# Order of the own-message products and the next table's products in the first layer of a relational graph network

## The chip, the cores and the metric

One core of one Trainium2 chip. The time is device microseconds (us) of one execution; smaller is better. TensorE has a granted clock that the profile gives as a share of full speed: 1.00 is 2.4 GHz, 0.50 is 1.2 GHz.

## The reference, cut to what matters

There are N = 3125 nodes with D = 128 features, 103,125 edges that are sorted by their target node, R = 16 relation types and three layers. The last 3125 edges before sorting are self-edges, one for each node.

```python
for l in range(3):
    ht = einsum('nd,rdo->nro', h, W_rel[l])          # a table: 16 rows per node
    h_rel = segment_sum(ht[src, etype], dst) + h @ W_loop[l] + b_rel[l]
    z = (h @ W_gat[l]).reshape(n, 4, 32)
    el, er = (z * attn_l[l]).sum(-1), (z * attn_r[l]).sum(-1)
    e = leaky_relu(el[src] + er[dst], 0.2)
    alpha = softmax of e over the edges of each dst
    h_gat = segment_sum(alpha * z[src], dst) + b_gat[l]
    hc = concat([h_rel, h_gat]) @ W_fuse + b_fuse
    if l == 0:
        hc = hc * sigmoid(concat([hc, mean(edge_weight)]) @ W_gate + b_gate)
    h = relu(hc)
out = layernorm(x + h)
```

## The kernel before, in words

**Tables and tiles.** For each layer there is a table in HBM with one row of 260 values for each pair of node and relation: 128 of the message, and 132 of z with its logits. The nodes are ranked by degree, most edges first, and cut into 25 tiles of 128 nodes, one node to a partition; tile 0 holds half as many nodes, each on two partitions. For a tile, GpSimd gathers the rows of the edges, one indirect DMA for the k-th edge of all 128 nodes (`fetch`, L620). The number of gathers of a tile falls with its number.

**Groups.** A tile's gathers come in groups: H (16, into `meta_nat`), M1 and M2 (16 each, into `late`), and the rest as T (into `scratch`). Here a tile has two or three groups: H, M1 and T in tiles 1 to 11, H and M1 in tiles 12 and 13, H and T in tile 0 and from tile 14 on. VectorE's `group` (L1465 to L1493) takes one group after the other: logits, maximum, sum of the messages (L1483); then it waits for the exp of ScalarE (`group`, L845), multiplies z by the weights (L1489) and sums (L1493), which frees the group's buffer for GpSimd's next gathers.

**The self-edges** are mostly not gathered. Each tile's own messages are computed in its place: TensorE makes the 16 products of its nodes into PSUM, ScalarE copies each to `self_rows` times a mask of the own edge's type (`own_messages`, L819, 16 operations), and TensorE sums the 16 with the loop product (`own`, L953 and L955) into PSUM, which ScalarE copies to `meta` (`own_sum`, L826). In the first layer this is `first_layer_own(t)`, from a copy of the tile's x ("x copy", L830) and its transpose; it must be done before VectorE starts tile t, and its sum before VectorE ends tile t. In what follows this is the **own block**.

**A tile's end and the next table.** When VectorE has finished tile t - 1 (L1516), TensorE transposes its sums (L1107, L1108), ScalarE adds biases, TensorE fuses (L1113, L1114), and in the first layer follows a gate: a product (L1123) and a tanh on ScalarE (L864). VectorE multiplies and applies the relu (`epilogue`, L1552, L1554) and so makes hT. From hT TensorE makes `next_table`: z (L946) and eight products (L1131), and then the sum of the tile's own messages of the next layer. ScalarE's `next_rows` copies z and products to `rows` (L873, twice L768) and masks the own messages; GpSimd stores `rows` to the table of the next layer (`store_tile`, L697), behind the H gathers of tile t + 1 in its queue.

**The order.** Each engine has one hand-written program with a loop over the tiles, so the order of its instructions is that of the text. In tile t of the first layer ScalarE does: the exp of H, the end of tile t - 1 with tanh, `next_rows(t - 1)`, the exps of the other groups, the copy of the sum of next-layer own messages, and then `first_layer_own(t + 1)`. TensorE does the transposes, fuse and gate of tile t - 1, `next_table(t - 1)` with its own sum, and then `first_layer_own`. VectorE does group H, then `epilogue(t - 1)`, then the other groups.

The waits around the change: `own` of TensorE waits for the masking (`s_masked`), `own_sum` for the sum (`s_own_ps`), `next_table` for hT from VectorE (`s_hT[0]`), `next_rows` for z and products and for the last store of `rows` to have landed (`s_stored`), and each exp for VectorE's logits (`s_logit`).

Of the kernel before, what the change touches and what calls it, by code (L numbers as in the profile page):

```python
# [26 lines left out]
def gnn_kernel(nc, x, src, dst, etype, eweight, W_rel, b_rel, W_loop, W_gat, attn_l, attn_r, b_gat,  # L27
# [6 lines left out]
    T = -(-N // P)  # L34
# [34 lines left out]
    with ExitStack() as ctx:  # L69
# [6 lines left out]
        def sem(name):  # L76
            return ctx.enter_context(nc.semaphore(name))
# [211 lines left out]
        s_own0 = sem("loop_and_self_messages_of_first_layer_ready")  # L289
# [90 lines left out]
        def bc(ap, n):  # L380

            return ap.rearrange("p (o f) -> p o f", o=1).to_broadcast([ap.shape[0], n, ap.shape[1]])
# [378 lines left out]
        def _(act):  # L761
# [42 lines left out]
            def own_er_and_z(t):  # L804

                s.activation(meta[:, bass.ds(t, 1), M_ER:M_LOOP],
                             ps_z[:, EL:ER].rearrange("p (o f) -> p o f", o=1), ACT.Copy)
                s.activation(self_z[:, bass.ds(t, 1), :], ps_z[:, 0:EL].rearrange("p (o f) -> p o f", o=1), ACT.Copy)
                s.activation(type_cur[:].rearrange("p (o f) -> p o f", o=1), self_type[:, bass.ds(t, 1), :], ACT.Copy)
                s.activation(shut_cur[:], no_self[:, bass.ds(t, 1)], ACT.Copy).then_inc(s_type_cur, 1)  # L810
                act.wait_ge(s_type_cur, n_own)
                return s.activation(self_z[:, bass.ds(t, 1), DH:EL:EX],
                                    ps_z[:, DH:EL:EX].rearrange("p (o f) -> p o f", o=1), ACT.Identity,
                                    bias=shut_cur[:])

            def own_messages():

                for r in range(R):
                    m = s.activation(self_rows[:, r], ps_table[:, r * D:(r + 1) * D], ACT.Copy,  # L819
                                     scale=type_cur[:, r:r + 1])  # L820
                m.then_inc(s_masked, 1)

            def own_sum(t, ready):
                act.wait_ge(s_own_ps, n_own)
                act.reg_add(n_own, n_own, 1)
                s.activation(meta[:, bass.ds(t, 1), M_LOOP:META], self_sum.rearrange("p (o f) -> p o f", o=1), ACT.Copy  # L826
                             ).then_inc(ready, 1)

            def first_layer_own(t):
                s.activation(x_cur[:].rearrange("p (o f) -> p o f", o=1), meta[:, bass.ds(t, 1), M_X:M_ELL], ACT.Copy  # L830
                             ).then_inc(s_x_cur, 1)
                act.wait_ge(s_rank_xT, n_first)
                s.activation(hT[1][:], xT_ranked, ACT.Copy).then_inc(s_hT[1], 1)
                act.wait_ge(s_first_ps, n_first)
                act.reg_add(n_first, n_first, 1)
                own_er_and_z(t).then_inc(s_er, 1)
                own_messages()
                own_sum(t, s_own0)

            n_g = counter(act, "act_group", 1)  # L840
            n_e = counter(act, "act_epi", 1)
# [1 line left out]
            def group():  # L843
                act.wait_ge(s_logit, n_g)
                s.activation(wgt[:, :, :, 0], logit[:], ACT.Exp).then_inc(s_wgt, 1)  # L845
                act.reg_add(n_g, n_g, 1)
# [20 lines left out]
            def next_rows(l, t):  # L867

                if l < L - 1:
                    act.wait_ge(s_stored, n_stored)  # L870
                    act.reg_add(n_stored, n_stored, 16)
                    act.wait_ge(s_z_ps, n_tab)
                    s.activation(rows[0][:, :, D:ROW], bc(ps_z[:, 0:D + H], R), ACT.Copy)  # L873
                    evacuate_half(0, 0)
                    evacuate_half(0, 1).then_inc(s_rows, 1)
                    act.reg_add(n_tab, n_tab, 1)
                    own_er_and_z(t)
                    own_messages()
# [1 line left out]
            n_stored = counter(act, "act_stored", 16)  # L880
            n_groups = counter(act, "act_groups", 0)

            def tile(l, t, first=False):
                n = act.value_load(tile_slots[0:1, bass.ds(t, 1)], min_val=PAIR, max_val=E)
                act.reg_add(n_groups, n, PAIR - 1)
                act.reg_alu(n_groups, n_groups, PAIR.bit_length() - 1, ALU.logical_shift_right)
                groups = act.snap(n_groups, min_val=1, max_val=E // PAIR + 1)
                group()
                if not first:
                    transposed(l)  # L890
                    fused(l)
                    gate(l)
                    next_rows(l, act.snap(n_last, min_val=0, max_val=T - 1))
                with act.If(groups > 1):
                    group()
                    with act.If(groups > 2):
                        group()
                with act.If(groups > 3):
                    act.reg_sub(n_groups, n_groups, 3)
                    with act.Fori(0, act.snap(n_groups, min_val=1, max_val=E // PAIR)):  # L900
                        group()
                if first:
                    act.wait_ge(s_merge_logit, l + 1)
                    s.activation(wgt[:, 0:2, :, 0], logit[:, 0:2], ACT.Exp).then_inc(s_merge_wgt, 1)
                elif l < L - 1:
                    own_sum(act.snap(n_last, min_val=0, max_val=T - 1), s_own)
                    act.reg_add(n_last, n_last, 1)
# [5 lines left out]
                act.wait_ge(s_saved[k], 16 * (T // 2 + 2 - k))  # L913
            act.wait_ge(s_meta_first, 16)
            act.wait_ge(s_own_type, 1)
            first_layer_own(0)
            first_layer_own(1)
            act.wait_ge(s_meta, 16)
            act.wait_ge(s_own_type, 2)
            n_last = counter(act, "act_last_tile", 0)  # L920
            for l in range(L):
                act.reg_mov(n_last, 0)
                tile(l, 0, first=True)
                if l == 0:
                    with act.Fori(1, T - 1) as t:
                        tile(l, t)
                        first_layer_own(t + 1)
                    tile(l, T - 1)
                else:
                    with act.Fori(1, T) as t:  # L930
                        tile(l, t)
                transposed(l)
                fused(l)
                gate(l)
                if l < L - 1:
                    next_rows(l, T - 1)
                    own_sum(T - 1, s_own)
# [3 lines left out]
        def _(pe):  # L941
# [88 lines left out]
            tile = itertools.count(ROUNDS)  # L1030
# [52 lines left out]
            def first_layer_own():  # L1083
                pe.wait_ge(s_x_cur, n_x_cur)
                pe.reg_add(n_x_cur, n_x_cur, 1)
                pe.transpose(xT_ranked, x_cur[:], ident[:]).then_inc(s_rank_xT, 1)
                pe.wait_ge(s_hT[1], n_hT[1])
                pe.reg_add(n_hT[1], n_hT[1], 1)
                pe.matmul(ps_z[:, 0:ER], hT[1][:], wz[:, 0, 0:ER], start=True, stop=True)
                for c in range(4):  # L1090
                    mm = pe.matmul(ps_table[:, 512 * c:512 * c + 512], hT[1][:],  # L1091
                                   wrel[:, 0, c * RC * D:(c + 1) * RC * D], start=True, stop=True)
                mm.then_inc(s_first_ps, 1)
                own(0, 1)
# [25 lines left out]
            def gate(l):  # L1120
                if l == 0:
                    pe.wait_ge(s_hc, n_e0)
                    pe.matmul(mix[3], wgate[:], hc[:], start=True, stop=True).then_inc(s_gate_ps, 1)  # L1123

            def next_table(l):
                if l < L - 1:
                    pe.wait_ge(s_hT[0], n_hT[0])
                    pe.reg_add(n_hT[0], n_hT[0], 1)
                    z_product(l + 1, 0, ER)
                    for c in range(4):  # L1130
                        mm = pe.matmul(ps_table[:, 512 * c:512 * c + 512], hT[0][:],  # L1131
                                       wrel[:, l + 1, c * RC * D:(c + 1) * RC * D], start=True, stop=True)
                        if c % 2:
                            mm.then_inc(s_chunk[c], 1)
                    pe.reg_add(n_tab, n_tab, 1)
                    own(l + 1, 0)
                if l == 0:
                    pe.reg_add(n_e0, n_e0, 1)
                pe.reg_add(n_e, n_e, 1)

            n_h = counter(pe, "pe_h2", 2)

            def tile(l):
                transpose_sums(l)
                pe.reg_add(n_h, n_h, 1)
                fuse(l)
                gate(l)
                next_table(l)

            with pe.Fori(2, T):  # L1150
                tile(0)
                first_layer_own()
            tile(0)
            tile(0)
            for l in range(1, L):
# [510 lines left out]
```

## Time and profile before

| | us |
|---|---|
| median of 3 runs (lowest to highest) | 3529.29 (3527.92 to 3530.02) |
| the profiled execution, its own time | 3529.9 |
| its span, first to last instruction | 3528.3 |
| busy: TensorE matmul / VectorE / ScalarE / GpSimd | 1207.3 / 2387.0 / 802.6 / 2420.4 |
| mean granted clock of TensorE | 0.645 |

The span lies 1.6 us below the time of its execution, and that 0.6 us above the median. The first layer's tiles run from about 217 us to 1396 us of the span, layer 1's from about 1405 us to 2468 us, and layer 2's until the end. In the rows, times are from the span's start; a row of the timeline is start, duration, engine, line, operation, what it writes and reads, and in brackets how long the engine had been idle and what ended that.

### The profile page before, as it was taken

The numbers are of one execution on the slowest core, as the hardware profiler recorded it, in microseconds if no ns is written. First come the engines' busy times: TensorE is split into PE (matmuls) and PEld (weight loads), VectorE is DVE, ScalarE is ACT, GpSimd is POOL, SyncE is SP. The second block draws the span as 40 slices with busy tenths as digits, with TensorE's granted clock in tenths as the row PEclk, the third lists the DMA queues.
The fourth block names the chain that finished last, engine by engine and source line by source line (L and its number), as shares of the span: only waits on it lengthen the run. The fifth ranks groups of instructions, "written<-read, shape, count | busy, mean of one in ns | idle before, by whom it ended". The sixth has DMA issues, their size and how long they took to land.

```text
span 3528.3 us, 25727 instructions
## 1 busy us (share of the span) xinstructions
PE 1207.3 (34%) x4647; PEld 835.0 (24%) x4647; DVE 2387.0 (68%) x3282; ACT 802.6 (23%) x2363; POOL 2420.4 (69%) x2570
## 2 busy tenths in 40 slices
PE   7844555555555555122233343344000000000000
PEld 5422333333344443111122222223000000000000
DVE  7636766676655553566677766776577778777786
ACT  3532333333333333121222223233000000000000
POOL 1457777766666553777777777775677777777776
PEclk9976777777777777555666656666555555555555
DMA  7874445444444433454445554554444334333332
GB/s 269 321 234 129 145 136 152 151 141 141 142 137 134 128 121 112 107 152 148 134 149 151 163 163 151 151 172 145 118 106 107 106 106 107 106 107 106 105 99 77
DMA packets 139793, 496.45 MB, mean 141 GB/s; under 512 B 43126, under 2 KB 49851, under 8 KB 130163
## 3 DMA queue, kind: packets, MB, share of 16 engines
q0 software_dynamic: 126576, 434.87, 42.3%
q1 hardware_dynamic: 13186, 61.26, 4.5%
q8 instruction: 9, 0.15, 0.0%
q14 instruction: 22, 0.17, 0.0%
HBM read 331.48 MB, written 164.52 MB: 141 GB/s over the span
## 4 chain that ended last, share of the span: by engine, by line
POOL 30%; issue 26%; PE 15%; DVE 12%; ACT 7%; DMA 5%; POOLq 2%; DVEq 1%; SPq 1%; ACTq 1%
POOL meta_nat L620 13%; POOL late L620 10%; POOL scratch L620 6%; PE ps_place L955 5%; ACT self_rows L819 5%; PE ps_table L1131 3%; DVE acc L1493 3%; PE ps_table L1091 2%; DVE meta_nat L1489 2%; DVE late L1489 2%; DMA late<-table,stage_mid 2%; DMA table<-rows 2%; PE ps_table L968 1%; DMA meta_nat<-table,stage_head 1%; DVE scratch L1489 1%
## 5 line engine op out<-in xcount | busy, mean ns | idle before, releaser
L620 POOL DMA_INDIRECT meta_nat<-table,stage_head x1200 | 1136.8, 947 | 475.9 <-issue 367.7
L620 POOL DMA_INDIRECT late<-table,stage_mid x624 | 590.7, 947 | 190.1 <-issue 187.7
L620 POOL DMA_INDIRECT scratch<-table,stage_tail x579 | 548.4, 947 | 208.6 <-issue 205.9
L845 ACT ACTIVATE ps_cnt<-logit 128x68 f32<-128x68 f32 x183 | 45.9, 251 | 1752.4 <-DVE logit L1475 1729.8
L1107 PE MATMUL ps_mix<-ident,hr 128*128 128x128 f32 x75 | 30.3, 404 | 1186.8 <-DVE hg L1516 1186.8
L955 PEld LDWEIGHTS ps_place<-self_rows,ident 128*128 128x128 f32 x2400 | 423.4, 277 | 0.0
L955 PE MATMUL ps_place<-self_rows,ident 128*128 128x128 f32 x2400 | 422.1, 359 | 0.0
L819 ACT ACTIVATE self_rows<-ps_table,type_cur 128x128 f32<-128x128 f32 x1200 | 316.8, 422 | 0.0
L1493 DVE TENSOR_REDUCE acc<-meta_nat 128x132 f32<-128x2244 f32 x75 | 308.4, 4111 | 7.7
L1107 PEld LDWEIGHTS ps_mix<-ident,hr 128*128 128x128 f32 x75 | 12.6, 168 | 1198.6 <-DVE hg L1516 1198.6
L1483 DVE TENSOR_REDUCE acc<-meta_nat 128x128 f32<-128x2048 f32 x75 | 282.8, 3771 | 0.0
L1131 PE MATMUL ps_table<-wrel,hT 128*128 128x512 f32 x400 | 270.2, 838 | 0.0
L1489 DVE TENSOR_TENSOR meta_nat<-meta_nat,ps_cnt 128x2244 f32<-128x2244 f32 x75 | 186.3, 2485 | 112.6 <-ACT ps_cnt L845 112.6
L1493 DVE TENSOR_REDUCE acc<-scratch 128x132 f32<-128x2112 f32 (+1 forms) x69 | 214.9, 3114 | 7.1
L1483 DVE TENSOR_REDUCE acc<-scratch 128x128 f32<-128x2048 f32 (+1 forms) x69 | 209.1, 3030 | 8.8
L953 PE MATMUL ps_place<-wz,hT 128*128 128x128 f32 x150 | 57.5, 486 | 440.2 <-ACT self_rows L819 440.2
L768 ACT ACTIVATE rows<-ps_table 128x1024 f32<-128x1024 f32 x150 | 153.6, 1025 | 170.7 <-PE ps_table L1131 78.0
L1465 DVE TENSOR_TENSOR raw<-meta_nat,er_cur 128x68 f32<-128x68 f32 x75 | 20.5, 274 | 238.7 <-DMA meta_nat<-table,stage_head 235.5
L1445 DVE MEMSET scratch<- 128x1920 f32 (+1 forms) x75 | 95.3, 1270 | 126.7 <-issue 126.7
L1489 DVE TENSOR_TENSOR scratch<-scratch,ps_cnt 128x2112 f32<-128x2112 f32 (+1 forms) x69 | 130.1, 1885 | 64.2 <-ACT ps_cnt L845 64.2
L1493 DVE TENSOR_REDUCE acc<-late 128x132 f32<-128x2244 f32 x39 | 159.9, 4101 | 4.0
L1483 DVE TENSOR_REDUCE acc<-late 128x128 f32<-128x2176 f32 x39 | 155.0, 3975 | 4.7
(265 smaller groups left out, 2195.6 us busy)
## 6 DMA issues: line engine op xcount, KB each, us to landing
table<-rows SPq DMA_DIRECT2D x25, 2080.0 KB, 7.7
meta_nat<-table,stage_head POOLq DMA_INDIRECT x1200
late<-table,stage_mid POOLq DMA_INDIRECT x624
scratch<-table,stage_tail POOLq DMA_INDIRECT x579, 2.8
meta<-meta_ranked SPq DMA_DIRECT2D x1, 2449.5 KB, 15.4
wrel<-in_L_gnn_W_rel POOLq DMA_DIRECT2D x2, 1024.0 KB, 13.9
meta_nat<-in_x SPq DMA_DIRECT2D x1, 832.0 KB, 20.1
table<-rows,stage_id POOLq DMA_INDIRECT x50, 7.9
```

Source lines behind the costliest of these rows:

```text
L620: pool.indirect_dma_start(out=slots[b][:, k, :], out_offset=None, in_=table[l % 2], in_offset=bass.IndirectOffsetOnAxis(ap=index, axis=0)) ...
L768: return s.activation(rows[k][:, j * R // 2:(j + 1) * R // 2, 0:D], ps_table[:, 1024 * j:1024 * j + 1024].rearrange("p (r f) -> p r f", f= ...
L819: m = s.activation(self_rows[:, r], ps_table[:, r * D:(r + 1) * D], ACT.Copy, scale=type_cur[:, r:r + 1])
L845: s.activation(wgt[:, :, :, 0], logit[:], ACT.Exp).then_inc(s_wgt, 1)
L953: pe.matmul(self_sum, hT[k][:], wz[:, l, ER:ZW], start=True, stop=False)
L955: mm = pe.matmul(self_sum, ident[:], self_rows[:, r], start=False, stop=r == R - 1)
L1091: mm = pe.matmul(ps_table[:, 512 * c:512 * c + 512], hT[1][:], wrel[:, 0, c * RC * D:(c + 1) * RC * D], start=True, stop=True)
L1131: mm = pe.matmul(ps_table[:, 512 * c:512 * c + 512], hT[0][:], wrel[:, l + 1, c * RC * D:(c + 1) * RC * D], start=True, stop=True)
L1445: v.memset(messages("T", 1, slots_of_tail + 1), 0.0)
L1483: v.tensor_reduce(acc[:, 0:D], messages(b, lo, K + 1).rearrange("p k d -> p d k"), AX.X, ALU.add).then_inc(s_part, 1)
L1489: v.tensor_tensor(weighted(b, 0, K + 1), weighted(b, 0, K + 1), wgt[:, 0:K + 1].to_broadcast([P, K + 1, H, EX]), ALU.mult).then_inc(s_prod ...
L1493: v.tensor_reduce(acc[:, D:ROW], slots[b][:, 0:K + 1, D:ROW].rearrange("p k f -> p f k"), AX.X, ALU.add).then_inc(s_acc, 1)
```

## The change

In the first layer the own block of the next tile is placed between the gate and the next table, on ScalarE and on TensorE. ScalarE's copy of its sum is placed behind the second exp, and `next_rows` behind that copy; the third exp then comes behind `next_rows`. The If of the third exp stands no longer within that of the second, in all layers. In layers 1 and 2 the order of the work is as it was.

```diff
             def first_layer_own(t):
...
                 own_er_and_z(t).then_inc(s_er, 1)
                 own_messages()
-                own_sum(t, s_own0)
...
-            def tile(l, t, first=False):
+            def tile(l, t, first=False, next_own=False):
...
                 group()
                 if not first:
                     transposed(l)
                     fused(l)
                     gate(l)
-                    next_rows(l, act.snap(n_last, min_val=0, max_val=T - 1))
+                    if next_own:
+                        first_layer_own(t + 1)
+                    if l:
+                        next_rows(l, act.snap(n_last, min_val=0, max_val=T - 1))
                 with act.If(groups > 1):
                     group()
-                    with act.If(groups > 2):
-                        group()
+                if next_own:
+                    own_sum(t + 1, s_own0)
+                if l == 0 and not first:
+                    next_rows(l, act.snap(n_last, min_val=0, max_val=T - 1))
+                with act.If(groups > 2):
+                    group()
                 with act.If(groups > 3):
...
-            first_layer_own(0)
-            first_layer_own(1)
+            for t in range(2):
+                first_layer_own(t)
+                own_sum(t, s_own0)
...
                     with act.Fori(1, T - 1) as t:
-                        tile(l, t)
-                        first_layer_own(t + 1)
+                        tile(l, t, next_own=True)
                     tile(l, T - 1)
...
-            def tile(l):
+            def tile(l, next_own=False):
                 transpose_sums(l)
                 pe.reg_add(n_h, n_h, 1)
                 fuse(l)
                 gate(l)
+                if next_own:
+                    first_layer_own()
                 next_table(l)

             with pe.Fori(2, T):
-                tile(0)
-                first_layer_own()
+                tile(0, next_own=True)
             tile(0)
             tile(0)
```

## Rows read from the trace of the kernel before

**Rows 1.** GpSimd's timeline: first gathers, tiles 2, 10, layers 0, 1; a store.

```profile
312.22 0.95 POOL L620 DMA_INDIRECT meta_nat<-table,stage_head  x1 [0.30 <-issue]
...
691.95 0.95 POOL L620 DMA_INDIRECT meta_nat<-table,stage_head  x1 [0.31 <-issue]
...
1075.38 1.00 POOL L697 DMA_INDIRECT table<-rows,stage_id  x1 [0.31 <-issue]
...
1496.27 0.95 POOL L620 DMA_INDIRECT meta_nat<-table,stage_head  x1 [0.30 <-issue]
...
1876.17 0.95 POOL L620 DMA_INDIRECT meta_nat<-table,stage_head  x1 [0.30 <-issue]
```

**Rows 2.** ScalarE's timeline: first exps of tile 24, then layer 1's 12, 16, 24.

```profile
1357.84 0.23 ACT L845 ACTIVATE ps_cnt<-logit 128x68 f32<-128x68 f32 x1 [0.62 <-issue]
...
1987.64 0.23 ACT L845 ACTIVATE ps_cnt<-logit 128x68 f32<-128x68 f32 x1 [10.56 <-DVE logit L1475]
...
2148.56 0.23 ACT L845 ACTIVATE ps_cnt<-logit 128x68 f32<-128x68 f32 x1 [18.26 <-DVE logit L1475]
...
2437.89 0.23 ACT L845 ACTIVATE ps_cnt<-logit 128x68 f32<-128x68 f32 x1 [12.60 <-DVE logit L1475]
```

**Rows 3.** Timeline, one period of a two-group tile, first layer.

```profile
1029.31 0.30 ACT L830 ACTIVATE attn_tmp<-meta 128x128 f32 x1
...
1039.75 0.77 PE L953 MATMUL ps_place<-wz,hT 128*128 128x128 f32 x2 [5.37 <-ACT self_rows L819]
...
1040.31 5.87 PE L955 MATMUL ps_place<-self_rows,ident 128*128 128x128 f32 x32
...
1047.46 0.23 ACT L845 ACTIVATE ps_cnt<-logit 128x68 f32<-128x68 f32 x1 [0.86 <-issue]
...
1049.99 0.37 ACT L864 ACTIVATE th<-ps_mix,gate_bias 128x128 f32<-128x128 f32 x1 [0.58 <-PE ps_mix L1123]
...
1055.06 0.81 PE L946 MATMUL ps_z<-wz,hT 128*128 128x136 f32 x2 [5.11 <-DVE hT L1554]
...
1060.68 1.02 ACT L768 ACTIVATE rows<-ps_table 128x1024 f32<-128x1024 f32 x1 [0.69 <-PE ps_table L1131]
...
1067.33 6.01 PE L955 MATMUL ps_place<-self_rows,ident 128*128 128x128 f32 x32
...
1073.67 0.30 ACT L830 ACTIVATE attn_tmp<-meta 128x128 f32 x1
```

**Rows 4.** Waits, 861 to 1322 us: waiter, releaser, total us, times, longest us.

```profile
PE ps_z L946 <- DVE hT L1554: 56.2, 11, 5.1
...
DVE meta_nat L1489 <- ACT ps_cnt L845: 71.2, 11, 6.6
```

**Rows 5.** Timeline, the same steps in a three-group tile, first layer.

```profile
664.54 0.30 ACT L830 ACTIVATE attn_tmp<-meta 128x128 f32 x1
...
676.68 0.77 PE L953 MATMUL ps_place<-wz,hT 128*128 128x128 f32 x2 [5.37 <-ACT self_rows L819]
...
677.25 4.84 PE L955 MATMUL ps_place<-self_rows,ident 128*128 128x128 f32 x32
...
690.96 0.82 PE L946 MATMUL ps_z<-wz,hT 128*128 128x136 f32 x2 [5.11 <-DVE hT L1554]
...
697.72 1.02 ACT L768 ACTIVATE rows<-ps_table 128x1024 f32<-128x1024 f32 x1 [1.47 <-PE ps_table L1131]
...
704.37 4.93 PE L955 MATMUL ps_place<-self_rows,ident 128*128 128x128 f32 x32
```

**Rows 6.** VectorE's timeline, third group's weighting to the next tile's first logits.

```profile
666.58 1.38 DVE L1489 TENSOR_TENSOR scratch<-scratch,ps_cnt 128x1188 f32<-128x1188 f32 x1
...
675.53 0.23 DVE L1475 TENSOR_TENSOR logit<-leaky,peak 128x68 f32<-128x68 f32 x1
```

**Rows 7.** Windows: stretch, length, busy PE, PEld, DVE, ACT, POOL, clock, DMA.

```profile
1029.00:1034.50 5.50, 4.20 (x11) 1.81 (x11) 2.33 (x6) 0.75 (x3) 2.41 (x3) 1.00 0.61 223
...
1055.00:1060.70 5.70, 5.58 (x10) 2.49 (x10) 4.97 (x10) 2.98 (x3) 4.10 (x5) 0.70 0.26 70
```

## The prediction

> **What bounds the kernel now.** The program runs on one core. I read the page first, then, for each engine, the gathers of GpSimd and the first exp of every tile, then the waits of the first layer and two of its tiles instruction by instruction. The question is which engine sets the step from tile to tile, and it has two answers. In layer 1 GpSimd does: every gather takes 0.95 us and the next follows 0.30 later, so a tile costs 1.25 us times its gathers and its one store. In the first layer GpSimd is as good in the early tiles: from the first gather of tile 2 to that of tile 10 pass 379.73 us there and 379.90 in layer 1 [rows 1]. So tiles 1 to 10 of the first layer are bound by GpSimd, whatever ScalarE and TensorE do.
>
> Later tiles have fewer gathers (34 in tile 10, 22 in tile 24, counted in the timeline), and in layer 1 the step falls with them: its first exps of tiles 16 and 24 lie 289.33 us apart, 36.2 a tile [rows 2]. In the first layer it stops falling. Tiles of two groups repeat every 44.36 us, from x copy to x copy [rows 3], and here nobody is busy throughout: VectorE waits for ScalarE's exp, TensorE for VectorE's gated hT [rows 4]. It is a ring. Read as one path, [rows 3] are: x copy 1029.31; the own block (transpose, z, eight products, masking on ScalarE) until TensorE starts the sum at 1039.75, 10.44; the sum until 1046.18, 6.43; copy of the sum, turn of ScalarE's loop and first exp at 1047.46, 1.28; exp to the next table's z at 1055.06, 7.60; z and products to the second evacuation, 5.62; evacuation, masking, sum to 1073.34, 12.66; to the next x copy, 0.33. Sum 44.36, the period.
>
> **The change, part by part.** *The own block moves between gate and next table.* Of the 7.60 from exp to z, ScalarE and TensorE use only the first 2.90 (exp, biases, fuse, tanh, which ends at 1050.36 [rows 3]). Then TensorE waits for VectorE's two long operations and the gating. The own block needs nothing of VectorE, so it now starts there and covers those 4.70; its 16.87 (10.44 and 6.43) are far longer than the wait that they cover, so hT is ready when the sum ends. In TensorE's queue the next z follows the own sum at once, without ScalarE's copy: 0.33 goes too. No instruction is added or removed in the block.
>
> *The new ring, two groups* [rows 3]: 2.90 + 10.44 + 6.43 + 5.62 + 12.66 + 1.28 = **39.33 us**, 5.03 less than 44.36. With the durations of a three-group tile [rows 5], 2.90 + 12.14 + 5.41 + 6.76 + 11.58 + 1.28 = 40.07. The terms that differ are TensorE's (I put it down to its clock), and the new order may mix them: the worst of each gives 42.17, the best 37.23. I take 39.33, since the ring binds only in tiles of two groups.
>
> *The second exp* now stands behind the own masking, some 13 us after the first (2.90 + 10.44), not behind the next table's masking (up to 7.60 + 5.62 + 6.65 = 19.9, the last from 1060.68 to the sum's 1067.33). VectorE gets its weights earlier; nothing is lost. If its data are late (early tiles, 20 us of gathers between the exps), ScalarE stands in this wait with own_sum and next_rows queued behind it, while TensorE goes on to the end of the next table's products, 25 us after the first exp: an exp up to some 20 us late costs nothing.
>
> *The third exp* now stands behind next_rows, at most 33.9 us after the first (2.90 + 12.14 + 5.41 + 6.76 + 6.65 with [rows 5]). From there VectorE needs 9.2 us to its next logits [rows 6] and 0.3 to start: 43.4 in all. Tiles of three groups are GpSimd's anyway, at (34 + 1) x 1.25 = 43.75 or more. I count nothing; tile 11 alone, with 33 gathers, could lose 0.9.
>
> *The copy of the own sum* moves out of the own block. It stands beside TensorE's z (0.81) and products; nobody waits for it, since its tile starts one step later.
>
> *next_rows* issues no DMA itself, but GpSimd's store of its rows stands ahead of the tail gathers in GpSimd's queue. The rows are done 26.4 us after the first exp (2.90 + 10.44 + 6.43 + 5.62 + 1.02), 28.2 with [rows 5]; the store now comes 27.9 us after it (1075.38 less 1047.46 [rows 1, 3]). A tie: I count 0, bounds 0 and 0.3 a tile, which GpSimd's room at 29 gathers and fewer (30 x 1.25 = 37.5 against 39.3) would take. In GpSimd-bound tiles the store comes a whole gather block after the second exp, and has room.
>
> *The split If and the start.* The third exp's test is no longer nested: a compare more on ScalarE per tile, in layers 1 and 2 in front of waits of 10 us and more for VectorE [rows 2]: nothing. Tiles 0 and 1, the first tile and the last (from its first exp on the same operations in the same order on the path) keep their times.
>
> **The sum.** GpSimd holds the first layer to layer 1's times, shifted by 691.95 - 1876.17 = -1184.22 [rows 1], as long as that is slower than the ring. In layer 1 the step from tile 12 to 16 is 40.23 on average [rows 2], above 39.33; after 16 it is below. So the first exp of tile 16 comes at 2148.56 - 1184.22 = 964.34, that of tile 24 eight rings later, 964.34 + 314.64 = 1278.98. Now it is at 1357.84 [rows 2]: 78.9 us earlier. Layers 1 and 2 shift as a block. 3529.9 (the profiled execution) less 78.9 is 3451.0; the median of the runs lies 0.6 lower: **3450 us**.
>
> What is late next: GpSimd until tile 16, then the shorter ring of ScalarE and TensorE. The most that could come is GpSimd to the end: 2437.89 - 1184.22 = 1253.67, 104 us, 3425. The ring at 42.17 would bind from tile 12: 1987.64 - 1184.22 + 12 x 42.17 = 1309.5, 48 us, 3481.
>
> **A rule against the rows.** In [rows 7] the own block's z and products ran at a granted clock of 1.00 (2.4 GHz throughout), the next table's at 0.70 (part of it at 1.2 GHz): 4.20 us of TensorE with a transpose of 0.3, against 5.58. Directly behind the own sum the next table's products would have TensorE already at work. The sum above keeps 5.62. The Trainium skill (TensorE: Matmul & The Clock Gate, Part 1) says that half rate is the default and that sustained activity releases the full rate. By that rule the 5.62 would be near 4, and the total near 3438; the trace agrees so far that the products that follow a sum most closely are the fast ones.
>
> **Rivals.**
> 1. *TensorE stays at the higher of its two levels* from own sum to next table. For: [rows 7]. Against: the own block starts after the gate, further from the sum before it, and may fall to the 12.14 of [rows 5]. Ring 39.33 - 1.7 = 37.6, eight rings 13.6 us less than 314.6, of which some 2 are lost since GpSimd then binds two tiles longer: 90 us, 3438 (3425 to 3443).
> 2. *A longer ring*: the worst mix of levels, or some 2 us more of ScalarE's turns. 42.17: 3481 (3466 to 3515).
> 3. *Nothing moves*: the ring is not what I read, and something that is hidden now has the same 44 us. Against: the path closes to the hundredth. 3529.
> 4. *Slower: ScalarE's jumps.* The body of the first layer's loop now has two separate Ifs with own_sum and next_rows between, and sequencer time around them stands on the path if it outlasts TensorE's sums. The price of a whole turn of the loop, with a copy, a load and register work, is 1.28 [rows 3]; two more would give rival 2. It decides at (1357.84 - 803.42) / 12 = 46.2 a tile, 6.9 above the ring; at 8 us a tile the total is 3543. Against: it needs six turns' worth, and both Ifs stand beside sums of 5.4 to 6.4 us. The Trainium skill (Runtime: NRT & Kernel Launch, Instruction fetch mechanics) says that a taken branch to a place outside the fetched window stalls until it is fetched; no row here shows such a stall on ScalarE.
>
> **How the numbers follow.** Forecast (3443 to 3466) 0.56, rival 1 0.20, rival 2 0.15, rival 3 0.05, rival 4 0.04. The range for 8 in 10 reaches into both neighbours: 3430 (most of rival 1) to 3488 (beyond the worst mix). A measurement of this kernel tells about 0.2%, 7 us, from no change: faster by more 0.91, within 0.05, slower 0.04.
>
> **What would show it.** Right: in tiles 17 to 24 of the first layer the x copy follows the tanh, the next z follows the own sum with no wait for hT, the period is 38 to 40; GpSimd's gathers of tiles 2 to 13 lie as in layer 1; the first exp of tile 24 comes at 1270 to 1290; layers 1 and 2 last as long as before. Wrong: a wait of GpSimd at the store, VectorE waiting for the third exp while GpSimd stands, a period above 42, or ScalarE idle for "issue" between the exps.

## The result and the profile after

The changed kernel takes **3448.17 us** (median of 8 runs, 3444.92 to 3451.33) against 3529.08 of the kernel before beside it (8 runs, 3526.42 to 3534.47): a ratio of 0.9769, 95% interval 0.9758 to 0.9779. 3450 was forecast. The profiled execution took 3445.61 (its span is 3444.0), 2.6 below the median, where the profiled one of before lay 0.6 above its own. So times read from the two profiles show some 3 us more gain than the medians.

First the points in time on which the sum rested, in the timeline of the kernel after: GpSimd's first gather of tiles 2 and 10, ScalarE's first exp of tiles 16 and 24, and GpSimd's first gather of layer 1.

```profile
310.38 0.95 POOL L620 DMA_INDIRECT meta_nat<-table,stage_head  x1 [0.30 <-issue]
...
689.79 0.95 POOL L620 DMA_INDIRECT meta_nat<-table,stage_head  x1 [0.30 <-issue]
...
961.90 0.23 ACT L844 ACTIVATE ps_cnt<-logit 128x68 f32<-128x68 f32 x1 [2.29 <-DVE logit L1482]
...
1274.25 0.23 ACT L844 ACTIVATE ps_cnt<-logit 128x68 f32<-128x68 f32 x1 [0.60 <-issue]
...
1321.25 0.98 POOL L620 DMA_INDIRECT meta_nat<-table,stage_head  x1 [7.91 <-issue]
```

From tile 2 to tile 10 pass 379.41 us (379.73 before [rows 1]). The first exp of tile 16, for which 964.34 was forecast, comes at 961.90 and still waits for VectorE's logits; that of tile 24 comes at 1274.25 and waits for ScalarE's own turn ("issue"). So GpSimd, with VectorE behind it, sets the pace up to tile 16, and the ring of ScalarE and TensorE from then on. Against 1357.84 [rows 2] the last one is 83.6 us earlier, and 47 us later layer 1 begins, as before. 1.8 of the 83.6 were there already at tile 2 (310.38 against 312.22). Counted from the first gather of tile 2, the kernel after is 23.7 us ahead at the first exp of tile 12, 39.4 at that of tile 16, 81.8 at that of tile 24.

One period of the kernel after, from the first exp of tile 21 to that of tile 22, in the timeline; its columns are those of [rows 3].

```profile
1158.45 0.23 ACT L844 ACTIVATE ps_cnt<-logit 128x68 f32<-128x68 f32 x1 [0.85 <-issue]
...
1160.97 0.37 ACT L863 ACTIVATE th<-ps_mix,gate_bias 128x128 f32<-128x128 f32 x1 [0.58 <-PE ps_mix L1129]
1161.24 0.30 ACT L830 ACTIVATE attn_tmp<-meta 128x128 f32 x1
...
1162.93 5.07 PE L1097 MATMUL ps_table<-wrel,hT 128*128 128x512 f32 x8
...
1165.74 0.23 DVE L1561 TENSOR_SCALAR hT<-th 128x128 f32<-128x128 f32 x1
...
1166.42 0.94 POOL L620 DMA_INDIRECT meta_nat<-table,stage_head  x1 [4.21 <-DVE acc L1500]
...
1173.02 0.36 ACT L844 ACTIVATE ps_cnt<-logit 128x68 f32<-128x68 f32 x1
...
1173.94 6.41 PE L961 MATMUL ps_place<-self_rows,ident 128*128 128x128 f32 x32
...
1180.18 0.40 PE L952 MATMUL ps_z<-wz,hT 128*128 128x136 f32 x2
...
1180.42 3.60 PE L1137 MATMUL ps_table<-wrel,hT 128*128 128x512 f32 x8
1180.50 0.28 ACT L826 ACTIVATE meta<-ps_place 128x128 f32 x1 [7.12 <-PE ps_place L961]
...
1184.05 1.02 ACT L768 ACTIVATE rows<-ps_table 128x1024 f32<-128x1024 f32 x1 [0.54 <-PE ps_table L1137]
...
1186.42 1.00 POOL L697 DMA_INDIRECT table<-rows,stage_id  x1 [0.30 <-issue]
...
1190.70 4.93 PE L961 MATMUL ps_place<-self_rows,ident 128*128 128x128 f32 x32
...
1196.91 0.23 ACT L844 ACTIVATE ps_cnt<-logit 128x68 f32<-128x68 f32 x1 [0.84 <-issue]
```

The period is 38.46 us, and the order is the one forecast. The x copy follows the tanh. hT is ready at 1165.97, 14.2 us before TensorE wants it; z follows the own sum with no wait (in brackets nothing). The second exp has no idle time before it: it stands 14.6 behind the first. The rows are done at 1185.07 and the store starts at 1186.42, behind a gather that ends at 1186.12: it waits for no rows. At 1166.42 GpSimd has stood 4.21 us for the buffer that VectorE frees: the ring holds GpSimd, not the other way round.

The waits of the kernel after, 955 to 1322 us, in the columns of [rows 4]:

```profile
DVE raw L1472 <- DMA meta_nat<-table,stage_head: 35.2, 9, 7.3
...
DVE meta_nat L1496 <- ACT ps_cnt L844: 20.7, 6, 5.3
...
PE ps_z L952 <- DVE hT L1561: 6.2, 2, 5.1
```

TensorE's wait for hT, 5.1 us in each tile before, is left in the last two tiles alone (5.1 and 1.1), which have no own block in front of it. VectorE's wait for the exp has shrunk, and what comes late in its place is the gather.

Windows of TensorE in the kernel after, in the columns start to end, length, busy TensorE, granted clock, DMA share, GB/s: own z and products of one tile, z and next table of the same tile, own z and products of the next.

```profile
1161.00:1168.10 7.10, 5.89 (x11) 0.76 0.15 40
1180.10:1184.10 4.00, 3.92 (x13) 1.00 0.38 100
1200.90:1207.90 7.00, 6.79 (x10) 0.58 0.11 26
```

The products of the third window, in the timeline:

```profile
1201.60 6.21 PE L1097 MATMUL ps_table<-wrel,hT 128*128 128x512 f32 x8
```

This is the main thing that came out otherwise than in the sum. Before, the products of the own block ran at 1.00 and those of the next table at 0.70 [rows 7]. Now it is the other way round.

### The profile page after: what moved, and what is told of

It is laid out like the page before. It is cut to its first block, busy times and chain, and to the rows that moved or that the text cites. A ratio compares the mean times of both kernels' runs of the same rounds, so it can differ in the third digit from the quotient of the medians.

```text
span 3444.0 us, 25705 instructions
## 1 busy us (share of the span) xinstructions
PE 1190.5 (35%) x4647; PEld 828.3 (24%) x4647; DVE 2384.1 (69%) x3282; ACT 799.7 (23%) x2363; POOL 2419.8 (70%) x2570
## 4 chain that ended last, share of the span: by engine, by line
POOL 36%; issue 28%; DVE 11%; PE 10%; DMA 6%; ACT 4%; POOLq 2%; DVEq 1%; SPq 1%; ACTq 0%
POOL meta_nat L620 15%; POOL late L620 13%; POOL scratch L620 6%; PE ps_place L961 3%; DVE acc L1500 3%; DMA late<-table,stage_mid 3%; ACT self_rows L819 2%; DVE late L1496 2%; PE ps_table L1097 1%; PE ps_table L974 1%; DMA table<-rows 1%; DMA meta_nat<-table,stage_head 1%; PE ps_table L1137 1%; DVE meta_nat L1496 1%; POOL table L697 1%
## 5 line engine op out<-in xcount | busy, mean ns | idle before, releaser
L961 PEld LDWEIGHTS ps_place<-self_rows,ident 128*128 128x128 f32 x2400 | 420.7, 276 | 0.0
L961 PE MATMUL ps_place<-self_rows,ident 128*128 128x128 f32 x2400 | 419.5, 357 | 0.0
L1137 PE MATMUL ps_table<-wrel,hT 128*128 128x512 f32 x400 | 226.7, 719 | 0.0
L1472 DVE TENSOR_TENSOR raw<-late,er_cur 128x64 f32<-128x64 f32 x39 | 10.5, 268 | 265.8 <-DMA late<-table,stage_mid 265.8
```

Source lines behind the costliest of these rows:

```text
L961: mm = pe.matmul(self_sum, ident[:], self_rows[:, r], start=False, stop=r == R - 1)
```

## The experiments

All times are medians beside runs of the kernel before on the same chip, which gave 3530.38 (first four), 3532.17 (next four) and 3531.2 us (last three).

**1. The copy of the own sum ahead of the second exp.** On ScalarE the copy returns to the end of the own block; all else is the changed kernel.

```diff
                     if next_own:
                         first_layer_own(t + 1)
+                        own_sum(t + 1, s_own0)
...
-                if next_own:
-                    own_sum(t + 1, s_own0)
```

> The changed kernel, but ScalarE copies the sum of the own messages in front of the second exp, not behind it. The second exp then waits for TensorE's sum too and comes some 21 us after the first instead of 15.5. Theory (the ring of ScalarE and TensorE sets the late tiles, GpSimd the early ones, and an exp up to 20 us late costs nothing): VectorE has its next logits some 12.7 us after the second exp, at 34 us, below the ring's 39; no change, 3448 within 5 us. Rival (the place behind the second exp is a part of the gain): VectorE's 5.5 us more per tile show in the tiles of the ring, 8 x 5.5 = 44 us or more, 3490 and up.

Measured: 3447.92 us, ratio 0.9764 (0.9751 to 0.9778), equal to the changed kernel. The second exp moved from 15 to 17 us after the first to 22, and the steps did not change. Where this copy stands is worth nothing here; the second exp has some 5 us of room.

**2. TensorE's new order with both exps behind `next_rows`.** ScalarE does gate, own block, its sum, `next_rows`, and only then the other exps.

```diff
                     if next_own:
                         first_layer_own(t + 1)
-                    if l:
-                        next_rows(l, act.snap(n_last, min_val=0, max_val=T - 1))
+                        own_sum(t + 1, s_own0)
+                    next_rows(l, act.snap(n_last, min_val=0, max_val=T - 1))
...
-                if next_own:
-                    own_sum(t + 1, s_own0)
-                if l == 0 and not first:
-                    next_rows(l, act.snap(n_last, min_val=0, max_val=T - 1))
```

> The changed kernel, but ScalarE's order in a tile is: gate, own block, copy of its sum, next rows, and only then the second and the third exp. TensorE's order is that of the change. Theory: the ring of ScalarE and TensorE keeps its 39 us, but the second exp comes 31 us after the first and VectorE needs 12.7 us from there to the next first exp: 43.9 in tiles of two groups, and 31.2 + 8 + 9.4 = 48.6 in tiles of three. From tile 6 on that is above GpSimd's steps: some 3515 to 3530, the gain is gone though TensorE's order is the new one. Rival (TensorE's order alone makes the gain): 3448.

Measured: 3559.02 us, ratio 1.008 (1.0064 to 1.0095), slower than the kernel before, and slower than I expected. Two-group tiles repeat every 43.4 to 45.7 (43.9 expected; the last, 41.8), but three-group tiles every 51.2 (48.6 expected). Their chain, in the timeline of this kernel:

```profile
756.28 0.23 ACT L844 ACTIVATE ps_cnt<-logit 128x68 f32<-128x68 f32 x1 [10.45 <-DVE logit L1478]
...
788.54 2.49 DVE L1492 TENSOR_TENSOR late<-late,ps_cnt 128x2244 f32<-128x2244 f32 x1 [15.28 <-ACT ps_cnt L844]
...
796.34 0.23 ACT L844 ACTIVATE ps_cnt<-logit 128x68 f32<-128x68 f32 x1 [7.90 <-DVE logit L1478]
...
796.84 2.19 DVE L1486 TENSOR_REDUCE acc<-scratch 128x128 f32<-128x1152 f32 x1
...
807.49 0.23 ACT L844 ACTIVATE ps_cnt<-logit 128x68 f32<-128x68 f32 x1 [10.44 <-DVE logit L1478]
```

VectorE stands 15.28 us for the second exp, which comes 31.8 after the first; then it does the second group and the third one after the other and only then makes the logits for which the next first exp waits, 51.2 after this one. The third exp comes right on its logits, so the third group's sum of 2.19 us stands on that path too; I had counted from the weighting on, as [rows 6] do, and left it out. So this half of the change without the other loses: TensorE's order pays only because ScalarE gives VectorE its second exp ahead of `next_rows`.

**3. The other half alone.** The kernel before, with the second exp ahead of `next_rows` and the own block at the tile's end as it was.

```diff
                     gate(l)
-                    next_rows(l, act.snap(n_last, min_val=0, max_val=T - 1))
+                    if l:
+                        next_rows(l, act.snap(n_last, min_val=0, max_val=T - 1))
                 with act.If(groups > 1):
                     group()
-                    with act.If(groups > 2):
-                        group()
+                if l == 0 and not first:
+                    next_rows(l, act.snap(n_last, min_val=0, max_val=T - 1))
+                with act.If(groups > 2):
+                    group()
```

> The kernel before with one part of the change: the second exp stands ahead of the next rows in the first layer (and the third behind them), while the own block stays at the end of the tile on both engines. Theory: the ring still holds TensorE's wait for hT and the own block one after the other, 44.4 in tiles of two groups; in tiles of three the path no longer passes the late second exp, 45.1 instead of 47.8, which gains in tiles 10 and 11 and lets GpSimd hold the tiles before: some 3505 to 3515, a fifth to a third of the gain. Rival (the earlier second exp is the whole gain): 3450.

Measured: 3520.83 us, ratio 0.9971 (0.996 to 0.9981), 9.5 us of the 81. The two-group step is 44.4, as expected; from the first exp of tile 12 to that of tile 24 pass 532.2 us (531.1 before). What is gained, 11.5 us counted from the first gather of tile 2, lies before tile 12. I had expected 6 to 16 us more. Two lines of its timeline show the ring that stays: TensorE waits the same 5.11 us for hT, and then the own block follows at the end.

```profile
1040.96 0.81 PE L949 MATMUL ps_z<-wz,hT 128*128 128x136 f32 x2 [5.11 <-DVE hT L1557]
...
1059.59 0.30 ACT L830 ACTIVATE attn_tmp<-meta 128x128 f32 x1
```

**4. The split If alone.** The kernel before, with only the third exp's If taken out of the second's, in all layers.

```diff
                 with act.If(groups > 1):
                     group()
-                    with act.If(groups > 2):
-                        group()
+                with act.If(groups > 2):
+                    group()
```

> The kernel before with the third exp's If taken out of the second's, in all layers, and nothing else. Theory: one compare more on ScalarE per tile, beside waits: 3529 within 3 us. Rival 4 of the prediction (jumps on ScalarE cost microseconds): 75 tiles by 0.5 us or more, 3565 and up; in the first layer alone 25 by 0.5, 3541.

Measured: 3531.01 us, ratio 1.0003 (0.9994 to 1.0012): nothing, in 75 tiles.

**5. Half of the own masking left out.** In tiles 2 to 24 of the first layer only 8 of the 16 maskings of the own block are made, and the sum takes older values for the other eight: this kernel leaves out 2.06 us of ScalarE's work per tile (the row of maskings takes 2.16 us instead of 4.22).

```diff
-            def first_layer_own(t):
+            def first_layer_own(t, masked=R):
...
-                own_messages()
+                own_messages(masked)
...
-                        first_layer_own(t + 1)
+                        first_layer_own(t + 1, R // 2)
```

> The changed kernel, with 8 of the 16 masked copies of the own block left out in tiles 2 to 24 of the first layer (the sum then takes old values for those relations); 8 x 0.26 = 2.1 us less on ScalarE between the own products and TensorE's sum. Theory (the ring binds from tile 16 on, and GpSimd before): tiles 17 to 19 meet GpSimd's own steps, 20 to 24 gain 2.1 each: 10 to 14 us, 3435. Rival A (GpSimd binds to the end of the layer): 3448. Rival B (the ring binds in every tile from 1 on): 23 x 2.1 = 48 us, 3400.

Measured: 3443.08 us, ratio 0.975 (0.9737 to 0.9763), 5 less than the changed kernel (the intervals just overlap), where 10 to 14 were expected. Tiles 17 and 18 went back to GpSimd's steps (38.8 and 38.4). From there on the ring took 39.1, 39.5 and 38.5 us, and 37.5 or less only in the last three tiles: 38.24 on average over the six, against 38.95 in the same tiles of the changed kernel. That is 0.7 less and not 2.06. TensorE took most of it back: over the six the own block is 1.4 us shorter, but the own sum up to the next z 0.95 longer. In the last three periods the own products took 6.18 us and the own sums with the loop product 6.86, at granted clocks of 0.58 and 0.57.

**6. Six maskings more.** Six more masked copies of the products, to memory that nobody reads, ahead of the own masking.

```diff
-            def first_layer_own(t):
+            def first_layer_own(t, more=0):
...
+                for i in range(more):
+                    s.activation(attn[:, i // L, i % L], ps_table[:, i * D:(i + 1) * D], ACT.Copy,
+                                 scale=type_cur[:, i:i + 1])
                 own_messages()
...
-                        first_layer_own(t + 1)
+                        first_layer_own(t + 1, 2 * L)
```

> The changed kernel, with 6 more masked copies (to memory that is not read) in the own block of tiles 2 to 24 of the first layer: 6 x 0.26 = 1.6 us more on ScalarE on the same place. Theory: the ring is 40.6 and binds from tile 12 or so, where GpSimd's steps fall to 40.2: 8 x 1.6 and up to 2 us in the tiles before: 12 to 16 us, 3462. Rival A (GpSimd to the end): 3448. Rival B (the ring in every tile): 36 us, 3484.

Measured: 3473.48 us, ratio 0.9833 (0.982 to 0.9847), 25 more than the changed kernel, nearly twice what I expected. The ring is a steady 40.96, 1.92 more than 39.04 for 1.56 us of work (six times 0.26 as reckoned), so that it binds earlier: from the first exp of tile 2 to that of tile 16 pass 9.1 us more, where I had counted 2, and from there to tile 24 15.1 more. The 1.92 lie only in part where the work was put. The own block has 0.91 of them, since its products took 4.79 us, less than in most tiles of the changed kernel. The way from the exp to the x copy has 0.72 and that from the second evacuation to the end of the next own sum 0.46; the turn is 0.26 shorter. This is TensorE again: the gate's product, in the timeline of this kernel, takes 0.80 us (0.49 in the ring's tiles of the changed one), and the window from 1141.0 to 1144.5 has a granted clock of 0.62.

```profile
1143.32 0.80 PE L1132 MATMUL ps_mix<-hc,wgate 128*128 128x128 f32 x2 [0.46 <-ACT hc L859]
```

**7. More work for GpSimd.** Two small memsets per tile of the first layer in GpSimd's queue, each waited for.

```diff
...
+                if l == 0:
+                    for _ in range(2):
+                        g.memset(more_work, 0.0).then_inc(s_work, 1)
+                        pool.wait_ge(s_work, n_work)
+                        pool.reg_add(n_work, n_work, 1)
```

> The changed kernel, with two memsets of 128 x 768 in GpSimd's queue behind the head gathers of each tile of the first layer, each waited for, d us together (1.6 to 2.5 by the memsets of the start, 0.3 us for 128 x 260). Theory: GpSimd binds tiles 1 to 16, so 16 d come whole, and of tiles 17 to 24 only two or three feel a part, some 18 d in all: with d = 2, 36 us, 3484. Rival A (GpSimd to the end): 24 d, 48 us. Rival B (the ring of ScalarE and TensorE in every tile): 0.

Measured: 3492.6 us, ratio 0.9893 (0.9878 to 0.9909), 44.4 more. The two cost 2.39 us per tile (first gather of tile 0 to that of tile 16: 762.0 us, 723.8 in the changed kernel), and counted from that first gather the first exp of tile 24 is 44.9 us, 18.8 tiles' worth, later. GpSimd binds through some 18 tiles, and the ring swallows the rest; were it the ring everywhere, nothing would have come, and 57 had GpSimd set all 24.

**8. Eight filler products ahead of the own block.** TensorE multiplies the identity with itself, into PSUM that nobody reads, in its waits for ScalarE: 5 behind the transposes, 1 each behind fuse, gate and the transpose of x. Nothing of the computation changes.

```diff
+            def fill(n, to):
+                for _ in range(n):
+                    pe.matmul(to, ident[:], ident[:], start=True, stop=True)
...
+                if next_own:
+                    fill(5, ps_table[:, 0:D])
                 fuse(l)
+                if next_own:
+                    fill(1, ps_table[:, 0:D])
                 gate(l)
...
```

> The changed kernel, with eight products whose results are not read placed in TensorE's waits between the transposes and the own block (5 behind the transposes, one each behind fuse, gate and the transpose of x). It measures the one term that came out longer than predicted: the own block's eight products took 4.7 to 6.2 us in the ring's tiles of the changed kernel, where the prediction took the 3.6 of the kernel before. Theory (they run at the lower level since TensorE is nearly idle between the next layer's own sum and them): they fall to some 3.6, the ring from 39.0 to some 37, the total by 8 x 2, 3433 to 3440. Rival (the level does not follow, or the filler delays fuse and gate): 3448 to 3460.

Measured: 3442.87 us, ratio 0.9749 (0.9736 to 0.9762), 3 to 10 us short of what I expected; the intervals of this ratio and of the changed kernel's overlap, so that by the time alone a gain is not certain. In tiles 13, 15, 19 and 21 to 23 the own products took 3.60 us and the x copy to the own sum 10.46, two hundredths from the forecast; in the others behind tile 12 the products stayed at 4.65 to 6.0, and the own sums (L961 alone) at 4.9 to 6.3 in all. Why the fillers worked in some tiles and not in others is open.

**9 and 10. Fillers in all waits of the ring,** also between products and sum: 10 and 12 in experiment 9, and 16 and 18, with 8 behind the transposes, in experiment 10.

```diff
...
                 mm.then_inc(s_first_ps, 1)
+                if more:
+                    fill(16, mix[0])
                 own(0, 1)
...
+                    if more:
+                        fill(18, mix[0])
                     own(l + 1, 0)
```

> The changed kernel with TensorE kept at work by products that nobody reads: the 8 ahead of the own block, 10 more between the own products and the own sum and 12 between the next table's products and the sum of the next layer's own messages, all in waits for ScalarE. Theory (the terms of the ring that came out long are TensorE's, by the level of its clock): own products at 3.60 us, own sums near the fastest seen, 4.9 us, in most tiles. Ring 2.79 + 10.46 + 4.9 + 3.87 + 6.10 + 4.9 + 1.12 = 34.1, up to 36.5 where the level does not follow. Below some 36.2 GpSimd's gathers bind to the last tile, which then sets the end: first exp of tile 24 some 934 to 940 us less 7 to 13 after that of tile 2, that is 921 to 930; total 3428 to 3438. Rival: the sums are paced by the weight loads or by the masking that they wait for, not by the clock: own sums stay at 5.5 to 6.9, and the total is that of the 8 fillers alone, 3443 within 4.

> As the kernel with fillers everywhere, with 8 instead of 5 behind the transposes, 16 instead of 10 behind the own products and 18 instead of 12 behind the next table's products. A filler took 0.11 us at the higher level, so 16 and 18 take 1.8 and 2.0 of waits of 5.4 to 6.1 us, and at most twice that at the lower level: they still end ahead of the masking. Theory: the level follows in more tiles; own sums 4.9 or less, total 3426 to 3436, 0 to 4 below the kernel with fewer. Rival: nothing more than with the 8 alone, 3443 within 4; or the fillers are late and the sum starts behind them: ring longer by 1 to 2, 3450 to 3465.

> The changed kernel itself, unaltered, as a measure on the same chip for the two kernels with fillers: 3448 within 4, ratio 0.977 within 0.001. Nothing is told apart by it alone.

Measured: experiment 9, 3435.89 us, ratio 0.9726 (0.9712 to 0.9739); experiment 10, **3430.14 us** (3427.89 to 3430.49), ratio 0.9711 (0.9697 to 0.9724), the fastest of all; the changed kernel beside them 3447.72, ratio 0.9763 (0.975 to 0.9777). All three totals lie where they were expected, though experiment 10 gained 5.7 us on experiment 9, where 0 to 4 were expected. From the timeline of experiment 10: GpSimd's first gather of tile 2; one own block of TensorE, first the products and then the sum; and VectorE's first operation on the gathers of tile 24 with the first exp of that tile:

```profile
314.56 0.95 POOL L620 DMA_INDIRECT meta_nat<-table,stage_head  x1 [0.30 <-issue]
...
1191.88 3.60 PE L1103 MATMUL ps_table<-wrel,hT 128*128 128x512 f32 x8
1195.31 3.73 PE L1091 MATMUL ps_mix<-ident 128*128 128x128 f32 x32
1200.87 0.46 PE L959 MATMUL ps_place<-wz,hT 128*128 128x128 f32 x2 [1.82 <-ACT self_rows L819]
1201.16 3.74 PE L961 MATMUL ps_place<-self_rows,ident 128*128 128x128 f32 x32
...
1254.60 0.28 DVE L1487 TENSOR_TENSOR raw<-meta_nat,er_cur 128x68 f32<-128x68 f32 x1 [10.11 <-DMA meta_nat<-table,stage_head]
...
1256.41 0.23 ACT L844 ACTIVATE ps_cnt<-logit 128x68 f32<-128x68 f32 x1 [1.19 <-DVE logit L1497]
```

Windows of the same kernel, from transposes to own products and from own sum to the next table, in the columns of the windows above:

```profile
1187.50:1198.80 11.30, 9.66 (x58) 1.00 0.66 214
1200.80:1208.60 7.80, 7.74 (x46) 1.00 0.40 102
```

A filler is two of the rows of L1091 and took 0.23 us (3.73 by 16), twice what I had reckoned, and still all 16 fit into the wait, of which 1.82 are left. In this block the products take 3.60 and the sum 3.74 us, at a granted clock of 1.00, where the changed kernel had 5.07 and 6.41 in the period shown. The own sum is 3.74 in every own block of the loop; the products are 3.60 in three of the eight periods behind tile 16 and 4.6 to 5.9 in the others. The way from tile 2's first gather to tile 24's first exp is 941.85 us, and VectorE has stood 10.11 us for the gathers of that tile. In layer 1 the same way was 941.62 (2437.89 less 1496.27 [rows 1, 2]), and the first gathers of tiles 2 to 24 lie within 0.7 us of layer 1's: the ring no longer sets the time, and the layer keeps layer 1's pace. That pace is GpSimd's, but for the last three tiles, where it waits 1.0 to 3.4 us for a buffer that VectorE frees (0.8 to 3.4 in layer 1 of the kernel before). This is the end that the prediction put down as the most that could come, 3425, as GpSimd's alone.

## Why the prediction was right, and where two terms were not

**The mechanism** held: a ring in the two-group tiles, cut by letting the own block cover the wait for hT, with GpSimd in front of it up to tile 16. The wait for hT is gone (experiment 3, which leaves the own block where it was, keeps it), the steps of tiles 17 to 24 are 37.5 to 40.3, 39.04 on average (39.33 forecast), and tile 24's exp is at 1274.25 (1278.98 forecast). Of those 4.7 us, 1.8 are the earlier start at tile 2, some 0.6 lie between there and tile 16, and 8 times 0.29 are 2.3. The medians (3448.17, with 3450 forecast) agree more closely than these, since the profiled execution was one of the faster.

**The terms of the ring,** each measured as the mean of the eight periods behind tile 16, beside the forecast (the own sum up to the next z, the next one to its end):

| from, to | forecast | measured |
|---|---|---|
| exp to x copy | 2.90 | 2.79 |
| x copy to own sum | 10.44 | 12.72 |
| own sum | 6.43 | 5.84 |
| z to second evacuation | 5.62 | 3.87 |
| evacuation, masking, next own sum | 12.66 | 12.29 |
| copy, turn, exp | 1.28 | 1.54 |
| period | 39.33 | 39.05 |

Two of these missed by about 2 us, in opposite directions, and the forecast owes its closeness to that, which is luck. **The own block's 10.44** was mis-sized: it measured 12.72, nearer the 12.14 of the three-group tile [rows 5], which had been kept for the range. The products that before followed a sum closely, at full clock, now come after the gate, behind TensorE's short operations and its waits between them, and take 4.8 to 6.2 us instead of 3.60. **The next table's 5.62** was mis-sized the other way: 3.87, since its products now follow the own sum directly, all at 3.60. This half is what the rule of rival 1 gave; what the prediction put against that rival, that the own block may fall to the lower level, came true with it. Experiments 8 to 10 show the cause: with nothing altered but TensorE's idle time, the 10.44 comes back where the products take 3.60 (10.46 and 10.47), and the total falls by 5, 12 and 18 us; in experiment 10 the larger part of this comes from the sums. The Trainium skill (TensorE: Matmul & The Clock Gate, Part 1) says that the lower rate is the default and that activity releases it; the trace agrees, at 3.60 against up to 6.2 us for the same eight rows.

**Which part does it.** Experiments 2 and 3: TensorE's order with a late second exp (31.8 us behind the first, where the kernel before had some 20) is 0.8% slower than before, the early exp without the order is 0.3% faster, and both together are 2.3% faster. The prediction called the second exp's new place harmless ("nothing is lost"). It is more than that: it is a condition of the gain.

**Where the gain lies.** "Tiles 1 to 10 are bound by GpSimd" was right for the gathers, and the sum, which went by gathers and by layer 1, was not touched by what it left out. But in tiles 8 to 12 of the kernel before the first exp already came every 47.8 us, further behind its gathers from tile to tile, and the buffers hid that from GpSimd. This is why 23.7 of the 81.8 us were gained ahead of tile 12.

**The steps that were to cost nothing** cost nothing: the store (it waits for no rows), the second exp, the copy of the own sum (experiment 1), the split If (experiment 4) and the tail (47.0 us from tile 24's exp to layer 1). The third exp of tile 11 was to lose 0.9 at the most; the gathers around it lie as in layer 1.

**The rivals.** *Longer ring:* refuted by 39.04, though the own block went its way. *Nothing moves:* refuted by the wait that is gone. *ScalarE's jumps:* refuted. In tiles 17 to 24 ScalarE has no idle time for "issue" between the first exp and the end of its masking, the turn took 1.54 us on average, and the split alone costs nothing (experiment 4). The Trainium skill (Runtime: NRT & Kernel Launch, Instruction fetch mechanics) tells of stalls behind taken branches, and no run here shows one, 1.0003 with the If split in all 75 tiles.

**What binds now.** Experiment 7 shows GpSimd in some 18 of the tiles, experiments 5 and 6 show the ring in the rest, and experiment 10 takes the ring away: GpSimd is then left, with VectorE in the last three tiles. By that, faster work of TensorE or ScalarE would then buy nothing more in this layer, though no run here tries it.

## What to carry to other kernels

When two engines wait for each other in a loop, read one period as a single path and move under its wait the block that needs nothing of what is waited for; then look at the same block on every other engine, since its new place on one queue can delay something on another (here the second exp decided between 2.3% faster and 0.8% slower). TensorE's durations did not move along with the blocks here (3.60 us became 4.8 to 6.2, and 5.62 became 3.87): price a moved block by the rows at either level. Where the engine that binds leaves TensorE waiting in a ring, products that nobody reads, put into those waits, can be worth trying: here they gave 18 us behind the 81 of the rearrangement.

## What was not expected of the hardware

- The same eight rows of 128x512 products took 3.60 us at a granted clock of 1.00 and 6.21 at 0.58, in neighbouring blocks; the own sum of sixteen messages took 3.74 at 1.00 with fillers, and 4.8 to 6.4 in the first layer of the changed kernel.
- The ring of the changed kernel never settles: its steps go 39.9, 38.7, 40.3, 39.8, 37.8, 38.5, 39.8, 37.5, with the level of TensorE; with 1.56 us more for ScalarE they became 40.96 each, but for the last.
- So ScalarE's time in the ring did not count at its own price: 2.06 us less gave 0.7 on average, 1.56 more cost 1.92, and TensorE's products and sums took other durations in both.
- Fillers cost nothing where they stood in a wait: 32 rows of them took 3.73 us in a gap of 5.6 us behind the products and left 1.82 of it unused.
